# A fused attention and table-lookup layer: first-round query products two batches wide, and the last weight loads of the key stage moved up

## What was changed

In the first round the query jobs take two batches each, as in the other rounds: eight jobs of 512 columns instead of sixteen of 256. The first two stand ahead of unit 0, the next two in units 0 and 1, the others are cut in halves over units 2 to 9. All eight transfers of the second half of the activations are issued in unit 0, ahead of the first value load; the weight pieces of the next round are loaded at units 8, 10, 12, 14 instead of 12 to 15, and the output weights 1 to 3 are split one step sooner, number 1 between the steps of the first query rotation. In the first batch the weight pieces 8 to 15 are issued behind key stores 0 to 4 instead of 0 to 7, and piece 15 is split ahead of V0's staging rather than behind it.

```diff
--- before.py
+++ after.py
@@ -63,6 +63,7 @@
     DQ_STEPS = 2 + LEAVES + (LEAVES - 2)
     LEAF7 = 14
     WARM = 24
+    FIRST_LOADS = ((8, 9), (10,), (11, 12), (13,), (14, 15))
     FIRST_PIECES = ((3,), (4,), (5,), (6,), (7,), (8,), (9, 10), (11,))
 
 
@@ -74,16 +75,14 @@
 
     AHEAD, LAG = 2, 3
 
-    JOBS = [(u,) for u in range(UNITS)]
-    WORK = {u - AHEAD: [(u, range(C))] for u in range(UNITS)}
-    DONE = {u - AHEAD: u for u in range(UNITS)}
-    for g in range(1, ROUNDS):
+    JOBS, WORK, DONE = [], {}, {}
+    for g in range(ROUNDS):
         for b in range(0, HB, 2):
             for h in range(REP):
                 j, u = len(JOBS), g * UNITS + b * REP + h
                 JOBS.append((u, u + REP))
                 at = g * UNITS + b * REP - 6 + 2 * h
-                if (g, b) == (1, 0):
+                if (g, b) == (0, 0):
                     WORK[u - AHEAD] = [(j, range(C))]
                     DONE[u - AHEAD] = j
                 elif (g, b) == (ROUNDS - 1, 2):
@@ -125,7 +124,7 @@
         for h in range(REP if g else 0):
             PIECE[g * UNITS + 1 + h] = ("wo", g, h)
         for h in range(REP if g + 1 < ROUNDS else 0):
-            PIECE[g * UNITS + (12 + h if g == 0 else 8 + 2 * h)] = ("wq", g + 1, h)
+            PIECE[g * UNITS + 8 + 2 * h] = ("wq", g + 1, h)
     EARLY = 2 * REP
     PIECE_AT = {at: EARLY + n for n, at in enumerate(sorted(PIECE))}
     READY = {(kind, g, h): PIECE_AT[at] + 1 for at, (kind, g, h) in PIECE.items()}
@@ -484,8 +483,8 @@
                     sp.wait_ge(rope_lo, 2 + b * HKV + g + 1)
                     sp.dma_start(k_scr[g, b], k_stage[:, g % 2].bitcast(F32)
                                  .rearrange("p l n -> p (l n)")).then_inc(k_stored[g % 2], 16)
-                    if first:
-                        load_split(A_SLOTS + g)
+                    for k in FIRST_LOADS[g] if first and g < len(FIRST_LOADS) else ():
+                        load_split(k)
                     if first and g == 0:
                         load_planes(0)
                         sp.dma_start(lut_t, lut_v[0]).then_inc(lut_in, 16)
@@ -568,10 +567,10 @@
                 if u % REP == REP - 1 and u + 1 < NU:
                     load_keys(u + 1)
                     load_mask(u + 1)
-                if u < REP:
-                    for c in (2 * u, 2 * u + 1):
+                if u == 0:
+                    for c in range(C):
                         load_turned(0, 1, c)
-                elif u < 2 * REP:
+                elif REP <= u < 2 * REP:
                     if u == REP:
                         sp.wait_ge(w_lo, A_PIECES + REP + 2)
                         sp.wait_ge(w4_tr, 2 * NB)
@@ -836,10 +835,10 @@
                 scores(u)
                 if u - 1 in SIDE:
                     pe.wait_ge(x_lo, 2 * SIDE[u - 1][0] + SIDE[u - 1][1] + 1)
-                if u > AHEAD:
+                if u >= AHEAD:
                     turn(u - 1)
                 for j, chunks in WORK.get(u, ()):
-                    if 1 <= u <= AHEAD:
+                    if u == 1:
                         query(j, chunks[:C // 2])
                         turn(u - 1)
                         query(j, chunks[C // 2:])
@@ -1083,7 +1082,7 @@
                         full_bit0()
 
                 if first:
-                    for k in range(A_PIECES - 4, A_PIECES - 1):
+                    for k in range(A_PIECES - 4, A_PIECES):
                         piece_hi(k)
                 if last:
                     split_hi(acc[:, 0, :], wq_in[0], 1, wq_s[:, 0, :, HI, :])
@@ -1098,7 +1097,6 @@
                     return
                 values_high(V0)
                 if first:
-                    piece_hi(A_PIECES - 1)
                     act.wait_ge(w_lo, A_PIECES)
                     full_bit0()
                 if b in K_ROW:
@@ -1140,9 +1138,9 @@
                 act.activation(query_parts(j, HI), fold(rope_job(j)[1], JOBS[j]), ACT.Copy).then_inc(rope_hi, 1)
 
             query_swap(0)
+            output_weights_hi(1)
             query_high(0)
             query_swap(1)
-            output_weights_hi(1)
 
 
             def exponent(u):
@@ -1191,8 +1189,8 @@
                 if u in SIDE:
                     act.wait_ge(w_lo, A_PIECES + PIECE_AT[u // UNITS * UNITS + REP] + 1)
                     x_high(*SIDE[u], pT_ps)
-                if u in (2, 3):
-                    output_weights_hi(u)
+                if u < AHEAD:
+                    output_weights_hi(AHEAD + u)
                 if u == NU - 7:
                     row_std(0)
                     row_std(1)
@@ -1518,10 +1516,9 @@
                         decode(b, OWN[b][g])
                 rope_low(b * HKV + HKV - 1, k_stage[:, (HKV - 1) % 2], (HKV - 1) % 2)
                 if first:
-                    for k in range(A_PIECES - 4, A_PIECES - 1):
+                    for k in range(A_PIECES - 4, A_PIECES):
                         piece_lo(k)
                     values_low(V0)
-                    piece_lo(A_PIECES - 1)
                     dve.wait_ge(w_lo, A_PIECES)
                     decode(b, 0)
                     decode(b, 1)
@@ -1604,6 +1601,7 @@
                                   query_parts(j, HI).bitcast(F32), ALU.subtract).then_inc(rope_lo, 1)
 
             query_cos(0)
+            output_weights_lo(1)
             query_add(0)
             query_low(0)
 
@@ -1676,17 +1674,16 @@
                     add_mask(u)
                 invert(u)
                 if u == 0:
-                    output_weights_lo(1)
+                    output_weights_lo(2)
                 if u == 1:
                     turned_low(u - 1)
+                    output_weights_lo(3)
                 if u in DONE and u not in LATE:
                     query_cos(DONE[u])
                 if u in SIDE:
                     x_low(*SIDE[u], pT_ps)
                 if u in DONE and u not in LATE:
                     query_add(DONE[u])
-                if u in (2, 3):
-                    output_weights_lo(u)
                 if u >= LAG and (u - LAG) % REP == REP - 1:
                     add_projection((u - LAG) // REP)
                 if u in PIECE:
```

## The program it belongs to

```python
q = (layernorm(x) @ wq)   # 32 heads of 128
k, v = ctx @ wk, ctx @ wv # 8 heads of 128
q, k = apply_rope(q), apply_rope(k)
attn = softmax(q @ k.T / sqrt(128) + mask)      # each k, v head serves 4 q heads
x = x + (attn @ v).reshape(bs, 256, 4096) @ wo
w = take_along_axis(lut4, codes4(qweight), axis=1)
x = x + layernorm(x) @ w.T + bias
```

## The kernel as it stood

| | |
|---|---|
| time, median of 3 | 2462.73 us (2462.13 to 2462.9) |
| the profiled execution's own time | 2463.84 us |
| its span | 2462.0 us, granted TensorE clock 1.00 |
| PE busy | 2451.7 us, 13182 matmuls |
| DVE, ACT, POOL busy | 1505.3, 1139.6, 455.6 us |

### Profiler output for the unedited kernel

How to read it: one execution, slowest core, us unless ns; L and a number is a source line. 1 busy time by engine, 2 the same in 40 slices (tenths; PEclk the granted TensorE clock), 3 DMA queues, 4 the chain that set the end, 5 groups by cost and what they waited for, 6 DMA issues and landing times.

```text
span 2462.0 us, 36269 instructions
## 1 busy us (share of the span) xinstructions
PE 2451.7 (100%) x13182; PEld 2119.4 (86%) x13182; DVE 1505.3 (61%) x3582; ACT 1139.6 (46%) x2499; POOL 455.6 (19%) x682
## 2 busy tenths in 40 slices
PE   9999999999999999999999999999999999999999
PEld 8998999988888888888888888888888888888887
DVE  7887776555655655555565655556555655565554
ACT  5555545454545454555554444444444444443110
POOL 1000001222222222222222222222222222222211
PEclk9999999999999999999999999999999999999999
DMA  7466568222222222222245411222121111214211
GB/s 250 152 209 203 179 221 272 80 69 87 61 86 69 78 80 75 86 69 78 71 147 189 146 61 60 70 68 65 57 73 60 61 61 60 67 63 160 89 69 52
DMA packets 178032, 255.39 MB, mean 104 GB/s; under 512 B 15552, under 2 KB 114112, under 8 KB 177856
## 3 DMA queue, kind: packets, MB, share of 16 engines
q1 hardware_dynamic: 177856, 253.08, 31.4%
HBM read 181.73 MB, written 71.30 MB: 103 GB/s over the span
## 4 chain that ended last, share of the span: by engine, by line
PE 96%; DVE 2%; DMA 1%; ACT 0%; issue 0%; SPq 0%; POOL 0%; ACTq 0%; DVEq 0%
PE bank L752 29%; PE bank L829 28%; PE bank L768 7%; PE bank L874 7%; PE bank L801 7%; PE bank L714 7%; PE bank L691 5%; PE bank L789 5%; PE bank L663 1%; DVE residual L1428 0%; DMA ln_row<-in_L_xattn_wk 0%; DVE residual L1421 0%; PE bank L672 0%; PE bank L779 0%; PE bank L652 0%
## 5 line engine op out<-in xcount | busy, mean ns | idle before, releaser
L752 PE MATMUL bank<-acts_split,weights_split 128*128 128x512 f32 (+1 forms) x3360 | 770.1, 379 | 0.0
L829 PE MATMUL bank<-weights_split,small_split 128*128 128x512 f32 x3072 | 741.4, 391 | 0.4 <-DVE small_split L1641 0.3
L829 PEld LDWEIGHTS bank<-weights_split,small_split 128*128 128x128 f32 x3072 | 574.1, 188 | 118.6 <-DVE small_split L1641 0.5
L752 PEld LDWEIGHTS bank<-acts_split,weights_split 128*128 128x128 f32 x3360 | 577.3, 189 | 97.1
L1765 POOL TENSOR_SCALAR probs<-probs,row_numbers 128x256 f32<-128x256 f32 x512 | 242.3, 486 | 1328.3 <-DVE row_numbers L1631 1328.3
L1620 DVE CUSTOM_DVE_ANT_0 probs<-bank,mask_tile 128x256 f32<-128x256 f32 x512 | 197.1, 421 | 252.2 <-PE bank L768 239.6
L1151 ACT ACTIVATE probs<-probs,row_numbers 128x256 f32<-128x256 f32 x512 | 256.6, 502 | 48.6 <-DVE row_numbers L1626 44.6
L1167 ACT ACTIVATE small_split<-bank 128x512 fp32r<-128x512 f32 x127 | 75.9, 598 | 402.9 <-PE bank L801 402.9
L1758 POOL TENSOR_TENSOR rope_x<-rope_x,sin_t 128x512 f32<-128x512 f32 (+1 forms) x140 | 168.1, 1201 | 488.2 <-ACT rope_x L1134 487.5
L1592 DVE SCALAR_TENSOR_TENSOR rope_a<-bank,cos_t 128x512 f32<-128x512 f32 (+1 forms) x140 | 90.4, 645 | 272.6 <-ACT rope_x L1134 272.6
L768 PEld LDWEIGHTS bank<-small_split 128*128 128x128 f32 x1536 | 217.9, 190 | 20.4 <-issue 0.5
(11 more groups left out here) (117 smaller groups left out, 2381.5 us busy)
## 6 DMA issues: line engine op xcount, KB each, us to landing
raw<-in_L_xattn_wq SPq DMA_DIRECT2D x61, 512.0 KB, 4.6
raw<-in_L_xattn_wo SPq DMA_DIRECT2D x60, 512.0 KB, 3.5
k_scratch<-small_split SPq DMA_DIRECT2D x64, 256.0 KB, 2.4
v_scratch<-small_split SPq DMA_DIRECT2D x32, 512.0 KB, 2.9
x_scratch<-raw SPq DMA_DIRECT2D x64, 256.0 KB, 2.8
acts_split<-x_scratch SPq DMA_DIRECT2D x32, 512.0 KB, 6.0
mask_tile<-in_mask_BxSxS_ff SPq DMA_DIRECT2D x64, 256.0 KB, 3.6
small_split<-k_scratch SPq DMA_DIRECT2D x64, 256.0 KB, 2.7
```

What stands on the lines that cost most here:

```text
L752: last = pe.matmul(query_bank(j)[:, 0:wide], wq_s[:, h, c, a, :], xT[:, c, m, b * S:b * S + wide], start=c == 0 and i == 0, stop=c == C - ...
L829: last = pe.matmul(out_ps[part][:, :], o_s[:, a, u % 2 * S + t * P:u % 2 * S + (t + 1) * P], wo_s[:, h, m, n * BANK:(n + 1) * BANK], start ...
```

## Timing with the edit

Change in run time: -0.16%.

| | before | changed |
|---|---|---|
| time, median of 20 runs each | 2463.16 us | 2458.95 us |
| range | 2461.02 to 2464.28 | 2457.88 to 2460.12 |
| ratio | | 0.9984, 95% interval 0.9977 to 0.9991 |
| profiled execution, its span | 2463.84, 2462.0 us | 2458.84, 2457.1 us |
| PE busy, matmuls | 2451.7 us, 13182 | 2448.4 us, 12990 |

The changed kernel is 4.2 us faster, 0.17%. The granted TensorE clock is 1.00 in both profiles.

The account below looks back on a forecast made before the run. TensorE, idle for 10.3 us in 2462.0, was taken to bound both places changed. Savings of 2.2 (query products) + 2.2 (first batch) + 0.1 (start of the units) = 4.5 us took 2462.7 to 2458.2, 8 in 10 between 2456.4 and 2461.4.

Parts of the forecast that it names:

- The price of the query matmuls: Query products of the first round: 384 matmuls of 256 columns become 192 of 512, 2.2 us less.
- The first batch: First batch, 32.42 to 59.41: 2.9 us lost to the late last weight piece; loads some 8 us sooner bring back 2.2.
- The price of the early loads: First batch: key stores behind the extra loads land later and hold ScalarE up, so only 2.2 of 2.9 us return.
- The start of the units: From 387.04 to 405.68: 1.3 us are gaps; wide jobs ahead of unit 0 hide the first rotation better, 0.1 us gained.
- the columns: Query products of the first round: fewer, wider matmuls at 227.9 instead of 2 x 119.8 ns, 2.2 us less.
- the risk: Start of the units: transfers and first rotation stall TensorE some 3 us each; with no first-batch gain it ends at 2466.5.

Follow-up runs that it names:

- The second kernel with wide jobs and late loads: Changed kernel with weight pieces 8 to 15 again behind key stores 0 to 7, piece 15 still split ahead of V0's staging: 2461.95 us, ratio 0.9995.

## Review

### Why the prediction was right, and where it missed

Forecast were 2458.2 us with a range of 2456.4 to 2461.4; measured 2458.95, 4.2 us below the kernel before (2463.16) where 4.5 were forecast. The main cause of the outcome is two independent savings of TensorE time: about 2.3 us from half as many, twice as wide query matmuls in the first round, and about 2 us from closed waits at the end of the first batch, where weight loads were issued sooner.

**The price of the query matmuls: right.** The sum said that 384 matmuls of 256 columns (119.8 ns each) become 192 of 512 (227.9 ns each), 2.2 us less. With only this part of the change made, the stretch from the first query product to unit 18 went from 141.87 to 139.59 us, and in five kernels with wide jobs and the changed kernel's order on VectorE there it lay within 0.06 us (139.54 to 139.60). In the dense units, where TensorE has no gap in either kernel, ten units took 73.06 us instead of 74.50, 0.14 us less each, which is 12 x 12 ns. The two prices read as 11.7 ns fixed for each matmul with its weight load and 108.1 ns for every 256 columns: halving the count at the same number of columns saves the fixed part only, 192 x 11.7 ns = 2.2 us. How the 11.7 ns divide between the matmul and its weight load, no run shows. By the Trainium skill ("TensorE: Matmul & The Clock Gate", section "Back-to-back issue gap") the gap of an isolated matmul is N / 2.4 + 2.5 ns, while in a stream of weight loads and matmuls both set the spacing; with the isolated 2.5 ns as the fixed part the saving would be, as an estimate by that page, 192 x 2.5 = 0.5 us. These fp32r matmuls with a weight load each showed 11.7 ns, and the measurement decides.

**The first batch: right in cause, and in size as far as it can be told.** The prediction had counted 2.9 us lost by TensorE at the end of the first batch, because the last weight piece came late and pushed decoding, and with it the remainders of the second batch's context that TensorE's key products need, back; it expected 2.2 us from earlier loads. The stretch from the first value product to the second batch's seventh key group was 40.5 to 41.2 us in five kernels with the early loads (mean 40.8) and 43.2 and 42.6 in two with the first batch as before (mean 42.9): 2.1 us, where single pairs give from 1.4 to 2.8. Counted from the start of the execution, the seventh key group began at 75.53 to 75.65 us in the three kernels with late loads and at 72.69 to 73.82 (mean 73.28) in the five with early ones: 2.3 us. What acts is the arrival of the loads: with the loads early and the old order of the splits it was 40.7 us, with the loads late and the new order 43.4, TensorE waiting 2.37 us until the first value block's result, which stands behind the late piece on ScalarE and VectorE, was out of its buffer. Before the change piece 15 was split at 43.56 us after a wait of 2.65 us; after it, pieces 12 to 15 were split from 36.71 to 40.60 without a wait for a load, the context remainders began at 52.38 instead of 55.42, and the 96 + 144 matmuls of values and keys had one wait counted among them, of 0.46 us.

**The price of the early loads: foreseen, and small.** The prediction held back 0.7 of the 2.9 us because key stores behind the extra loads would land later and hold ScalarE up. They did: the slowest of the first batch's key stores took 5.1 us to land instead of 3.0, and ScalarE waited 0.49 and 1.00 us for them. That the slowest store took 2.1 us longer with two loads of 512 KB issued at a time agrees with what the Trainium skill ("DMA: Bandwidth & Descriptors", section "Queues, rings and completion order") says of one queue, that each engine consumes its descriptors in ring order, so that a later transfer starts behind the earlier ones. Behind the first of ScalarE's waits the splits of weight piece 11 came some 0.5 us later, and TensorE waited 0.46 us for them. From 32.25 to 55.07 us it did 96 matmuls of 512 columns, 21.9 us of work, in 22.8: 0.9 us were left lost. Of these the stores account for about half: where the one wait for a store came only behind piece 11 (1.9 us with the first batch's part of the change alone, 1.7 with the loads early and the splits in the old order), TensorE had no wait counted and took 22.4 and 22.3 us for the same matmuls.

**The start of the units: the sum held, its reading did not.** The prediction counted 1.3 us of gaps there and 0.1 us gained; with 2.33 us for the stretch from the first query product to unit 18 and 2.2 for the columns it came out so. But it saw the risk in the eight activation transfers ahead of the first value load and in the rotation of the first job. The transfers cost nothing: with the value load issued ahead of them the first value product waited the same 0.81 us. That wait, which the prediction had not named, came from VectorE's order: the remainder of the transposed probabilities stood behind the fourth job's rotation, now twice as wide. GpSimd's sine product of the rotation took 1.29 us (0.74 before), and until its end VectorE was held in a step that otherwise takes 0.17 us; then came the cosine product and the sum. With the remainder put ahead of the rotation, the wait moved to the next unit's scores (0.8 us) and a transpose (0.5 us), and the stretch grew by 0.6 us. Counted as the prediction did, at 119.8 and 227.9 ns, the gaps from the first query product to the first value product came to 1.4 us in the changed kernel (108 wide and 18 narrow matmuls and two sets of transposes in 29.1 us), where they had been 1.3: the change closed old gaps there and opened others of the same size, so that the 0.1 us is as much luck as forecast. Which order would close these too was not tried.

**What stays open.** The medians resolve less than the traces: the query part alone gave 2.5 us and the first batch's part alone 1.2, together 3.7 against 4.2 for both, each interval some 2 us to either side. The second kernel with wide jobs and late loads was 1.3 us faster than the kernel before, the four with wide jobs and early loads 3.3 to 4.2. Two stretches that the change does not touch vary from profile to profile: from the second batch's seventh key group to the first query product 310.63 to 311.39 us, from unit 18 to the end 1933.09 to 1933.96. The second is not a wait: 32 dense units late in it took 233.71 us in five of the eight profiles and 233.81 in three, and such a difference of 0.04% in pace goes through nearly all of the stretch, at a granted clock of 1.00. One of the three is the first batch's part alone, but two are kernels with both parts, so the pace does not go with the change; what sets it stays open.

### What to carry to other kernels

Where TensorE is busy to within 10 us of the whole, price a change by the pace of unbroken stretches, not by mean recorded times: two matmuls of half the width cost one fixed part more (here 11.7 ns), and that times the count was the saving to 0.1 us. A wider operation also holds up whatever stands behind it in its engine's order: here a wait of 0.81 us appeared that was not there before. A wait for an operand may start several engines upstream: here a weight load issued 8 us later than it could be (37.4 instead of 29.5 us) showed as a wait for context remainders 13 us after the piece was split, on an engine that was busy with decoding in between. When an effect is as small as the scatter of the runs, compare stretches of identical work in the traces, and put each part of the change alone into several kernels. A stretch that nothing touched tells how far to trust the others.

### What the runs showed of the hardware

- Unbroken fp32r matmuls of 256 and 512 columns, each with its own weight load, ran at 119.8 (48 query products) and 227.9 ns (24 value products): 11.7 ns fixed and 108.1 ns for 256 columns, at a granted clock of 1.00. In a stretch of 48 query products of 512 columns it was 226.7 ns.
- The same stretch of a TensorE-bound kernel repeats to 0.06 us in five executions of different kernels (139.54 to 139.60 us), while 1933 us of dense work vary by 0.9 us, and most of that is one of two paces 0.04% apart (233.71 or 233.81 us for the same 32 units), both at a granted clock of 1.00.
- A key store of 256 KB on the busy queue of the first batch took 2.7 us to land in the median and 3.0 at most before, 3.3 and 5.1 with the loads in pairs.
- VectorE was held while GpSimd ran a tensor product: the negation of the row maxima, on 128x2 elements that GpSimd has no part in, took 0.17 us nearly always, and 0.46 (before) and 0.73 us (changed kernel) where it met GpSimd's sine product; it ended 0.02 to 0.03 us behind that product.
